# Two heads of self-attention share one 32-row tile of the accumulator in PSUM

### Which function is being tuned?

```python
def _L0_attn_ref(x, W_q, W_k, W_v, W_out):          # x: (16, 256, 128), H = 16, D_K = 8
    q = (x @ W_q.T).reshape(Bx, Sx, H, D_K).transpose(0, 2, 1, 3)
    k = (x @ W_k.T).reshape(Bx, Sx, H, D_K).transpose(0, 2, 1, 3)
    v = (x @ W_v.T).reshape(Bx, Sx, H, D_K).transpose(0, 2, 1, 3)
    scores = jnp.einsum('bhsd,bhtd->bhst', q, k) / jnp.sqrt(jnp.float32(D_K))
    attn = jax.nn.softmax(scores, axis=-1)
    out = jnp.einsum('bhst,bhtd->bhsd', attn, v)
    out = out.transpose(0, 2, 1, 3).reshape(Bx, Sx, D)
    return out @ W_out.T

x = x + _L0_attn_ref(_layernorm(x, axis=-1), ...)
x = x + _L0_xattn_ref(_layernorm(x, axis=-1), ctx_1024, ctx_1024, mask, ...)
x = x + _L0_ffn_ref(_layernorm(x, axis=-1), ...)
```

### What was edited?

Two heads share one tile of 32 rows: a head's 8 columns and its column of ones lie in the first or in the last 16 of 48 columns of `v_cols`, with zeros between, and the weights of a product are 32 neighbouring columns, so that one head writes rows 0 to 15 (zeros to the others) and the other rows 16 to 31 of the same accumulation, now over four units. `sums` uses 512 of its 1024 columns. `keep_o` copies those; `turn_o` makes four transposes into one small buffer; `normalise` is one reciprocal and one product for the whole batch. W_v and W_out are reordered on the host so that the heads stand in the new order.

```diff
+PITCH = 48
-    v_cols = sb("v_cols", [P, ST, NH, 32])
+    v_cols = sb("v_cols", [P, ST * NPAIR, PITCH // 16, 16])
-    o_cols = o_or_xs[:, 0:4 * S].rearrange("p (q s) -> p q s", q=4)
-    rec_a, attn = sb("rec_a", [P, ST, NH]), sb("attn", [P, ST, NH, DK])
+    o_cols = o_or_xs[:, 0:2 * S].rearrange("p (q s) -> p q s", q=2)
+    rec_a, attn = sb("rec_a", [P, ST * NH]), sb("attn", [P, ST * NH, DK])
...
-        "turn_o": lambda b, m: [("attn", 2 * b + m + 1)],
+        "turn_o": lambda b: [("attn", b + 1)],
...
 def times_v(b, u):
             pe.wait_ge("probs", 8 * b + u + 1)
+            g, second = h0 // 8, h0 // 4 % 2
             for k in range(4):
-                last = eng.matmul(sums[32 * k:32 * k + 32, (h0 // 4) * S:(h0 // 4 + 1) * S], v_cols[:, m, h0 + k, :],
-                                  probs[u % NPROB][:, PLACE[k], :], start=(m == 0), stop=(m == ST - 1))
+                last = eng.matmul(sums[32 * k:32 * k + 32, g * S:(g + 1) * S],
+                                  v_cols[:, NPAIR * m + 4 * g + k, second:second + 2, :].rearrange("p a w -> p (a w)"),
+                                  probs[u % NPROB][:, PLACE[k], :], start=(u % 4 == 0), stop=(u % 4 == 3))
...
 def turn_o(b):
-            for m in range(ST):
-                ps = small.take(pe, "turn_o", b, m)
-                for q in range(4):
-                    last = eng.transpose(ps[:, q * P:(q + 1) * P], o_cols[:, q, m * P:(m + 1) * P], ident[:, :])
-                last.then_inc(sem["turn_o"], 1)
+            ps = small.take(pe, "turn_o", b)
+            for m in range(ST):
+                for q in range(2):
+                    at = (2 * m + q) * P
+                    last = eng.transpose(ps[:, at:at + P], o_cols[:, q, m * P:(m + 1) * P], ident[:, :])
+            last.then_inc(sem["turn_o"], 1)
 def turn_attn(b):
-            pe.wait_ge("attn", 2 * (b + 1))
+            pe.wait_ge("attn", b + 1)
...
 def keep_v(b):
-            eng.activation(v_cols[:, :, :, 0:DK],
-                           small.at("v", b)[:, 0:ST * P].rearrange("p (m h d) -> p m h d", m=ST, h=NH),
+            eng.activation(v_cols[:, :, 0:3:2, 0:DK],
+                           small.at("v", b)[:, 0:ST * P].rearrange("p (i s d) -> p i s d", s=2, d=DK),
                            ACT.Copy).then_inc(sem["v_cols"], 1)
 def keep_o(b):
-            eng.activation(o_cols[:, :, :].rearrange("p q s -> p (q s)"), sums[:, :], ACT.Copy).then_inc(sem["o_cols"], 1)
+            eng.activation(o_cols[:, :, :].rearrange("p q s -> p (q s)"), sums[:, 0:2 * S], ACT.Copy).then_inc(sem["o_cols"], 1)
...
 def normalise(b):
-            for m in range(ST):
-                ve.wait_ge("turn_o", 2 * b + m + 1)
-                cols = small.at("turn_o", b, m)[:, :].rearrange("p (h w) -> p h w", w=32)
-                eng.reciprocal(rec_a[:, m, :], cols[:, :, DK]).then_inc(sem["rec_a"], 1)
-                ve.wait_ge("rec_a", 2 * b + m + 1)
-                eng.tensor_tensor(attn[:, m, :, :], cols[:, :, 0:DK],
-                                  rec_a[:, m, :].unsqueeze(2).to_broadcast([P, NH, DK]), ALU.mult).then_inc(
-                    sem["attn"], 1)
+            ve.wait_ge("turn_o", b + 1)
+            cols = small.at("turn_o", b)[:, :].rearrange("p (h w) -> p h w", w=16)
+            eng.reciprocal(rec_a[:, :], cols[:, :, DK]).then_inc(sem["rec_a"], 1)
+            ve.wait_ge("rec_a", b + 1)
+            eng.tensor_tensor(attn[:, :, :], cols[:, :, 0:DK], rec_a[:, :].unsqueeze(2).to_broadcast([P, ST * NH, DK]),
+                              ALU.mult).then_inc(sem["attn"], 1)
...
+    by_tile = lambda w: w.reshape(2, 2, 4, DK, D).transpose(0, 2, 1, 3, 4).reshape(P, D)
-        "attn_w": np.stack([turned(L0_attn_W_q), turned(L0_attn_W_k), A(L0_attn_W_v).T, A(L0_attn_W_out).T], 1),
+        "attn_w": np.stack([turned(L0_attn_W_q), turned(L0_attn_W_k), by_tile(A(L0_attn_W_v)).T, by_tile(A(L0_attn_W_out).T)], 1),
```

More of the change, by code:

```diff
@@ L260, in program @@
     late = [k_stack[0][:, :, :].rearrange("p a s -> p (a s)").bitcast(F32), k_stack[1][:, :, :].rearrange("p a s -> p (a s)").bitcast(F32),
-            v_cols[:, :, :, :].rearrange("p m h d -> p (m h d)"), probs[2][:, :, :].rearrange("p a s -> p (a s)")]
+            v_cols[:, :, :, :].rearrange("p i a w -> p (i a w)"), probs[2][:, :, :].rearrange("p a s -> p (a s)")]
     w2_late = [r[:, 0:W2] for r in late] + [w2_t[(LATE + n) % NW] for n in range(NW)]
@@ L512, in turn_attn @@
                 return
-            pe.wait_ge("attn", 2 * (b + 1))
+            pe.wait_ge("attn", b + 1)
             ps = small.take(pe, "turn_attn", b)
             for m in range(ST):
-                last = eng.transpose(ps[:, m * P:(m + 1) * P], attn[:, m, :, :].rearrange("p h d -> p (h d)"),
+                last = eng.transpose(ps[:, m * P:(m + 1) * P], attn[:, m * NH:(m + 1) * NH, :].rearrange("p h d -> p (h d)"),
                                      ident[:, :])
@@ L852, in keep_o @@
                 return
-            ac.wait_ge("turn_o", 2 * b)
+            ac.wait_ge("turn_o", b)
             ac.wait_ge("pv", 8 * (b + 1))
-            eng.activation(o_cols[:, :, :].rearrange("p q s -> p (q s)"), sums[:, :], ACT.Copy).then_inc(sem["o_cols"], 1)
+            eng.activation(o_cols[:, :, :].rearrange("p q s -> p (q s)"), sums[:, 0:2 * S], ACT.Copy).then_inc(sem["o_cols"], 1)
         def keep_attn_t(b):
@@ L997, in constants @@
             ve.wait_ge("const_v", 1)
-            eng.memset(v_cols[:, :, :, DK:DK + 1], 1.0).then_inc(sem["const_v"], 1)
+            eng.memset(v_cols[:, :, 0:3:2, DK:DK + 1], 1.0).then_inc(sem["const_v"], 1)
             ve.wait_ge("const_p", 3)
@@ L1783, in load_tile @@
                 sp.wait_ge("pv", 8 * NB)
-                sp.wait_ge("turn_o", 2 * NB)
+                sp.wait_ge("turn_o", NB)
                 sp.wait_ge("y", t + 1 - NL)
```

### What does the profiler show before the change?

How to read it: one execution, slowest core, us unless ns; L and a number is a source line. 1 busy time by engine, 2 the same in 40 slices (tenths; PEclk the granted TensorE clock), 3 DMA queues, 4 the chain that set the end, 5 groups by cost and what they waited for, 6 DMA issues and landing times.

```text
span 781.5 us, 15733 instructions
## 1 busy us (share of the span) xinstructions
PE 643.9 (82%) x5475; PEld 472.1 (60%) x5475; DVE 541.7 (69%) x1229; ACT 412.1 (53%) x751; POOL 472.7 (60%) x618
## 2 busy tenths in 40 slices
PE   3585889999999989889898989899977977799940
PEld 2462437676575745656555675758564866799940
DVE  8473578887888887887788857575774454545528
ACT  1124565757657556465573756665656542345524
POOL 1111153776957779678686558575767566645545
PEclk9676999999999989899898999998999989989985
DMA  4456557668496771653533866445117385477327
GB/s 165 88 151 197 137 140 204 156 181 198 141 223 144 203 187 61 155 129 111 140 83 100 268 183 161 149 134 150 48 53 248 98 314 170 160 240 223 97 82 256
DMA packets 103917, 123.61 MB, mean 158 GB/s; under 512 B 10101, under 2 KB 79869, under 8 KB 103840
## 3 DMA queue, kind: packets, MB, share of 16 engines
q1 hardware_dynamic: 98432, 113.76, 52.0%
q0 software_dynamic: 4544, 8.47, 3.2%
q10 hardware_dynamic: 864, 0.39, 0.2%
HBM read 74.76 MB, written 48.35 MB: 158 GB/s over the span
## 4 chain that ended last, share of the span: by engine, by line
PE 58%; DVE 18%; ACT 8%; issue 8%; DMA 3%; POOL 2%; another core or an unknown queue 1%; ACTq 1%; SPq 1%; DVEq 0%; POOLq 0%
PE sums L494 9%; PE small L641 9%; PE small L573 7%; DVE max_a L1126 5%; PE big L481 4%; PE big L341 4%; PE big L343 3%; PE big L342 3%; PE small L559 3%; PE big L457 3%; DVE fold_w L1376 2%; DVE buffer L1199 2%; PE big L355 1%; PE small L507 1%; ACT o_or_xs L855 1%
## 5 line engine op out<-in xcount | busy, mean ns | idle before, releaser
L1126 DVE TENSOR_REDUCE max_a<-big 128x4 f32<-128x1024 f32 x100 | 119.5, 1219 | 51.8 <-PE big L457 51.3
L847 ACT ACTIVATE probs<-big 128x1024 f32<-128x1024 f32 x112 | 108.3, 1031 | 61.7 <-PE big L481 55.1
L1577 POOL TENSOR_TENSOR buffer<-buffer,rec_b 128x1024 f32<-128x1024 f32 x32 | 60.9, 1905 | 76.9 <-DVE rec_b L1219 76.9
L1614 POOL DMA_INDIRECT xs_dram<-xn,slots x64 | 65.0, 1015 | 49.4 <-DVE slots L1288 33.2
L494 PE MATMUL sums<-probs,v_cols 128*32 128x256 f32 x1024 | 84.0, 401 | 3.4 <-DVE max_a L1126 3.1
L1569 POOL TENSOR_TENSOR buffer<-buffer,max_b 128x1024 f32<-128x1024 f32 x32 | 61.0, 1905 | 31.4 <-DVE max_b L1203 31.2
L573 PE MATMUL small<-buffer 128*128 128x128 f32 x512 | 61.3, 278 | 0.9 <-DVE buffer L1228 0.9
L573 PEld LDWEIGHTS small<-buffer 128*128 128x128 f32 x512 | 58.4, 192 | 4.1 <-issue 4.0
L641 PE MATMUL small<-setup_or_hidden 128*128 128x128 f32 x432 | 57.0, 288 | 4.4 <-ACT setup_or_hidden L909 2.1
L641 PEld LDWEIGHTS small<-setup_or_hidden 128*128 128x128 f32 x432 | 53.4, 201 | 7.4 <-ACT setup_or_hidden L909 4.1
L1624 POOL DMA_INDIRECT y_dram<-key_or_y,places x40 | 40.8, 1019 | 20.6 <-issue 14.0
(11 more groups left out here) (280 smaller groups left out, 1828.4 us busy)
## 6 DMA issues: line engine op xcount, KB each, us to landing
fold_gh<-w_dram SPq DMA_DIRECT2D x18, 512.0 KB
setup_or_hidden<-w SPq DMA_DIRECT2D x27, 322.0 KB
buffer<-a_all SPq DMA_DIRECT2D x16, 512.0 KB
buffer<-u_all SPq DMA_DIRECT2D x16, 512.0 KB, 6.7
u_all<-buffer SPq DMA_DIRECT2D x30, 256.0 KB, 3.9
parts_dram<-parts SPq DMA_DIRECT2D x32, 192.0 KB
q_stack<-parts_dram SPq DMA_DIRECT2D x32, 192.0 KB
k_stack<-parts_dram SPq DMA_DIRECT2D x32, 192.0 KB
```

The source lines that it names most:

```text
L847: eng.activation(probs[u % NPROB][:, :, :].rearrange("p h s -> p (h s)"), big.at("key", b, u)[:, :], ACT.Exp, scale=SCALE_A).then_inc(sem[ ...
L1126: eng.tensor_reduce(max_a[:, m, h0:h0 + 4].rearrange("p (a half) -> p half a", half=2), big.at("max", b, u)[:, :].rearrange("p (half a t) ...
L1577: eng.tensor_tensor(s_b[:, m, :, :], s_b[:, m, :, :], rec_b[:, m, :].unsqueeze(2).to_broadcast([P, NX, T2]), ALU.mult).then_inc(sem["p_b"], 1)
L1614: eng.indirect_dma_start(xs_dram, bass.IndirectOffsetOnAxis(ap=slots[:, b, at:at + 1], axis=0), xn3[b % 2][:, m, :], None, bounds_check=NE ...
```

### How long did it take before?

| | |
|---|---|
| median of three | 760.73 us (760.29 to 763.71) |
| profiled execution, its span | 781.5 us |
| busy in the span | PE 82%, DVE 69%, ACT 53%, POOL 60% |
| chain that ended last | PE 58%, DVE 18%, ACT 8%, issue 8%, DMA 3%, POOL 2% |
| one step without tiles, granted TensorE clock (share of full) | 280 to 288 us: 1.00; 288 to 292: 0.56; 292 to 296: 0.59; 296 to 311: 1.00 |
| the copy of `sums` (L855), the transposes (L507) | 16 of 1024 ns; 128, from 85.5 to 602.3 us |

### Faster or slower?

Change in run time: -0.29%.

The changed kernel takes 760.64 us (median of 22 executions) where the kernel before takes 762.97 us (22): a ratio of 0.9971, interval 0.9957 to 0.9984, so 2.2 us faster. The forecast was 755 us, from 760.73 for the kernel before.

The account below looks back on a forecast made before the run. VectorE was taken to bound the attention handover in eleven steps without tiles (2.5 us), copy and transposes to be on the chain in five with tiles (3 to 4 us); stated sum 6 to 6.5 us, less a little: 755 us, range 749 to 763.

Parts of the forecast that it names:

- the clock of TensorE: Fewer transposes before TensorE's idle stretch: its slow stretch grows 1 us per step without tiles, about 766 us; slower outcome 0.10.
- A little will be swallowed by other waits: Whole kernel: a small, unsized part of the summed 6 to 6.5 us is lost to other waits, giving 755 us.
- in the eleven steps without tiles VectorE bounds this place: Attention output to projection: three reductions, normalising, fourth reduction form the chain; copy and transposes end before VectorE is free.
- The term for VectorE: Normalising in the eleven steps without tiles: 0.98 us becomes about 0.76, saving 0.2 to 0.25 a step, some 2.5 us.
- The term for the steps with tiles: Five steps: shorter copy, four transposes, one small buffer; first tile's split comes 0.5 to 0.8 us earlier, 3 to 4 us.

### Why was the prediction right in direction and wrong in size?

The change was forecast to save 5.7 us (760.7 to 755) and saved 2.2 us, ratio 0.9971 (0.9957 to 0.9984). The time lay inside the forecast range, 749 to 763 us, which also holds no change at all. The terms of the forecast, 2.5 us for the steps without expert tiles and 3 to 4 us for those with them, add up to 5.5 to 6.5 us, and not to 6 to 6.5 as it says.

**The main cause.** The change does shorten the attention's path, but in the kernel as it stands TensorE, now earlier, waits for the loads of the stacked q and k, which the next batch's scores need: 14.5 us of waits on matrix products and weight loads, against 0.6 us in the kernel before (6.57 us in five waits on the matrix products alone, where the kernel before has none). The loads sit in SyncE's queue behind the store of a weight, which waits for GpSimd to split it, and, in the step that begins the experts' tiles, behind the loads of four tiles. In three of the five steps they landed no earlier than in the kernel before (320.7, 352.2 and 453.0 us against 320.2, 352.2 and 452.4). With these loads issued ahead of the store, the changed kernel took 756.16 us (0.9913), while the same move left the kernel before at 761.38 us (0.999). Up to the last copy of the accumulator in PSUM the trace is then 5.6 us shorter than that of the kernel before with the same move (593.80 to 588.23 us). With two of the four tiles' loads put behind as well, the pair was 758.41 us (0.9943) and 762.47 us (0.9998). So the change is worth 4.1 to 5.2 us with the waits gone or nearly gone, and 2.2 us with them. How much of the difference is the waits is known to a factor of two: 2.1 us with both loads and store reordered (0.9971 to 0.9943), 4.4 us with the store alone behind the loads (0.9971 to 0.9913). A smaller loss, 1.7 us in the trace, lies behind the last copy and is told under the clock of TensorE below.

**"A little will be swallowed by other waits"** was the step that failed most. It put 0.3 to 0.8 us (6 to 6.5 less 5.7) where 2.1 to 4.4 us stood. The sum took each shortened place as passed on to the end and asked only for what else happens at that place, not for which transfer, issued by an engine that does not become faster, would be needed next. Its time of arrival was in the trace before: in the first profile of the kernel before, the products that need it waited 0.28 and 0.54 us for it in two steps, so it had no slack there.

**That in the eleven steps without tiles VectorE bounds this place, and the copy and the transposes are not on the path,** was wrong for the steps 0 to 4, and for the kernel's time. There TensorE computes the cross-attention's keys right behind the transposes, so the copy and eight transposes set the start of that work. From the second copy to the seventh the change saves 1.8 us (164.13 to 162.35); with the copy of all 1024 columns and eight transposes put back and the loads ahead of the store, the 1.8 us are gone (164.16), and with the normalising cut in two again nothing is lost (161.94). The forecast read one step at 310 us, and took it for all eleven.

**The term for VectorE, 2.5 us,** for one reciprocal and one product in place of two of each, was right for the step that was read (0.98 to 0.73 us), but the times give no one answer to the end. With the normalising in two halves the kernel took 760.7 us (0.997) where the changed one has 0.9971: what the halves lost was regained in the waits for the stacked loads, 3.78 us instead of 6.57. With the loads ahead of the store the halves took the kernel from 0.9913 to 0.9983, which holds 2.6 us of waits for those loads, and 1.4 us between the seventh and the eleventh copy (126.32 to 127.69, granted clock 0.91 in both). With two tiles' loads put behind as well they cost 1.9 us from the second copy to the last (471.19 to 473.07), but the times are equal (758.41 and 758.16 us), since that execution was 2.1 us shorter ahead of the second copy, where the kernel before varies by 1.3 us with no edit. What the term is worth to the end stays open. As the Trainium skill says (VectorE: DVE Perf Modes, section on the TRN2 errata), an instruction of VectorE that reads SBUF pays a fixed latency beside the time of its elements. The trace shows such a fixed part for the product here, which reads one operand from PSUM and one from SBUF: 128 more elements cost the product 134 ns (291 to 425), so that one product is cheaper than two by 157 ns.

**The term for the steps with tiles, 3 to 4 us,** had about the right size where hardly anything waits: from the eleventh copy to the last 185.48 us before and 182.64 us after with the loads ahead of the store, and 186.38 and 182.80 us with two tiles' loads put behind as well, where the kernel before had a wait of 0.86 us. In the kernel as it stands 0.7 us is left of it (185.60 to 184.86), since a wait of 2.70 us for the stacked loads falls in the first of these steps.

**The clock of TensorE** was named as the way to the other side, by a longer slow stretch in each step without tiles. It did not come there: from the second copy to the eleventh both kernels have a mean granted clock of 0.96. It came elsewhere: after the last normalising the granted clock is 0.54 where it was 1.00, the lower of its two levels (1.2 GHz), and start to start the passes of the experts' first product take 0.21 us there and 0.12 us at the full clock. The Trainium skill (TensorE: Matmul & The Clock Gate, section What's actually happening) says that the lower level is the state without activity, and that activity lifts it. In the trace the changed kernel makes four transposes less ahead of this place, and with eight made again the clock there was 1.00. That the four transposes are the reason is not shown: in the first profile of the kernel before, which makes eight, the clock in this place was 0.50 too. The stretch from the last copy to the end is 1.7 us longer in the changed kernel (165.4 to 167.1). The trace places this in two groups of twelve passes at the lower clock, here and some 31 us after the last copy, 1.2 and 1.0 us longer than in the kernel before, less 0.5 us by which the first group begins earlier; over the 40 us from the last copy the mean granted clock is 0.87 against 0.96. No run changed the clock alone.

### What carries over to other kernels?

Before a gain on one path is added up over the steps, look up for each kind of step which engine's work follows at once, and when the next transfer that this path needs will land. If an engine that the change does not touch issues that transfer behind a wait of its own, the gain ends at its arrival; here the order in that queue was worth 2.1 to 4.4 us, as much as the change. Read one step of every kind, and let a step count only for those that have the same work behind it.

### What did the runs show of the hardware?

Some stretches of the trace repeat closely and others do not: from the second copy to the eleventh two profiles of the kernel before differ by 0.5 us (291.78 and 291.29), from the first to the second by 1.3 us (31.65 at a granted clock of 0.95 and 32.94 at 0.90), and from the last to the end by 16 us. A table of stretches can resolve what the time of the whole does not, but only for stretches that repeat. A reciprocal of VectorE on 32 elements of each partition takes 348 ns and one on 16 takes 248, so 16 elements cost 100 ns, where a product takes 134 ns for 128. The changed kernels ran at a lower mean clock of TensorE: 0.917 in the mean of the timed executions of the changed kernel, where executions of the kernel before had 0.925.
